# A transformer block's first batch: the prologue by halves of its tokens, its side work in another order, and products of zeros on PE

## The chip, the cores and the metric

One Trainium2 chip, one of its cores. The metric is the device time of one execution in microseconds (us), the median of several runs. Engines are named as in the profile: PE is TensorE (matmul), DVE VectorE, ACT ScalarE, POOL GpSimd, SP SyncE, which here only issues DMAs (transfers).

## What is computed

x has 8 batches of 1024 tokens of width 256, all f32. With `mod = silu(c) @ wmod` cut into six parts (sa, ca, ga, sb, cb, gb) of 256 for each batch:

```python
ga = (2 * (ga >= 0) - 1) * jnp.maximum(jnp.abs(ga), 0.25)
gb = (2 * (gb >= 0) - 1) * jnp.maximum(jnp.abs(gb), 0.25)
h = _layernorm(x, axis=-1) * (1 + ca) + sa
x = x + ga * _L0_attn_ref(h, Wq_w, Wq_b, Wk_w, Wk_b, Wv_w, Wv_b, Wo_w, Wo_b)
h = _layernorm(x, axis=-1) * (1 + cb) + sb
x = x + gb * _L0_ffn_ref(h, W_fc, W_proj)
```

The attention has 16 heads of 16. Its scores go through two softmaxes: an inner one over each causal block of 128 keys, then the ordinary one over all 1024 keys (masked places hold 0 there and still count). The feed-forward part is relu squared between two matrices, and then a count of spikes over five steps.

## The kernel before

**Groups, steps, pieces.** Four heads form a group (g), a batch has four groups, and a group is worked through in nine steps, so there are 36 steps a batch (`PERIOD`) and 288 in all. In a step n PE makes the transposed scores of one unit of 512 queries for each of the four heads (`scores`, L797 and L800) into two alternating banks `score0` and `score1`; ACT takes them with exp (`first_exp`, L1052); sums, their inverses, the second exp and the products with v follow some steps later. The inner softmax subtracts the maximum of each block, which `maxima` makes beforehand: PE computes a tile of 128 x 1024 scores into one of two `ring` banks (L772, L775), DVE reduces it (L1156). The maxima of group 0 are split in two bf16 parts (`split_maxima`, L1170), turned by PE (`turn_maxima`, L785), copied by ACT to `m_sb`, and loaded by SP as rows of `q_st`. One-hot rows of `k_st` pick them.

Everything else is cut into pieces with the kinds T1 (transpose of the normalised x, L682, taken by ACT with the modulation, L980), QK (one projection of 128 features by 512 tokens, L706), V, AT, O, T2, F1 and so on. Tables give each piece its step and its place in it, for batch b+1 `FRONT`, for earlier ones `BACK`: a hand-written order that all engines follow with semaphores. A QK piece is taken twice by ACT (f32 and bf16, L999, L1000), split by DVE or POOL in three operations into three bf16 parts (`split_first`, L1287 to L1291; `finish`, L1459 to L1463), stored by SP to DRAM in three DMAs (`store_parts`, L553) and read back as stacks of 96 rows, `q_st` and `k_st` (L592 for group 0, L564 for the others).

**The prologue,** ahead of step 0, works on batch 0. SP issues its loads in one queue, in the order of L588 and what follows: all of x (`load_x`), c, the constants, all of the modulation weights, the one-hot rows, the four weight matrices and biases. DVE makes the statistics of eight tiles of 128 tokens, ACT the logarithm and the exponential of 1/sqrt, DVE Newton's step and the normalisation (L1280). PE multiplies silu(c) with the columns of wmod (`columns_of`, L868), transposes (T1 0 to 3), projects (QK 0 to 3, of which QK n reads the lower half of the tokens for even n), then makes the bias product (L882), the gates (L887), the second columns, QK 4 to 7, and the first ten of the 18 tiles of maxima of group 0, among them V 0 and V 1. DVE splits QK 0 to 3, makes the gates (L1335 to L1342), the output bias in bf16 parts (L1343 to L1352) and clears the bank `pv` (L1353) before it reduces the first tile. POOL copies the one-hot rows eight times and splits QK 4 to 7. In front of the tiles SP stores the four QK pieces and then loads eight stacks, one each of q and k for each head, with all 1024 tokens (L592).

The first waits of PE and ACT in this order are:

```python
pe.wait_ge(mod_in, 32)
pe.wait_ge(silu, 1)
columns_of(0)
...
act.wait_ge(mod_in, 32)
act.activation(c_e, c_T, ACT.Exp, scale=-1.0).then_inc(mod_exp, 1)
```

`mod_in` counts c and the modulation weights together.

## Time and profile before

| | us |
|---|---|
| median of 3 runs | 2334.8 |
| the runs | 2330.03 to 2336.23 |
| the profiled execution's own time | 2336.34 |
| its span, first to last instruction | 2334.5 |
| PE busy | 2192.1 (94%) |
| DVE busy | 1732.6 (74%) |
| ACT busy | 1510.2 (65%) |
| POOL busy | 1166.3 (50%) |
| mean granted TensorE clock | 0.989 |

The profile's times are counted from the start of the span. A share of busy time is an average over stages; what bounds a stage is read from what was waited for in it.

### The profile page before, as it was taken

The page shows a single profiled execution, that of the slowest core. Times are in us where ns is not written, and L with a number is a line of the kernel's source. Part 1 is how long each engine was busy: PE and PEld are TensorE (multiplying, and loading weights), DVE is VectorE, ACT ScalarE, POOL GpSimd, SP SyncE. Part 2 cuts the span into 40 slices and gives each one's busy share as a digit, 9 for nine tenths or more (in the row PEclk, how much of TensorE's full clock was granted, in tenths as well). Part 3 has the DMA queues.
Part 4 walks back from the last instruction along what each step waited for, and adds up shares of the span by engine and source line. Part 5 has one row for each costly group of instructions (what it writes and reads, how often), then busy time and mean ns, then how long its engine had stood idle before and what let it go on. Part 6 is the DMA issues. An engine that isn't in the chain of part 4 may idle for free.

```text
span 2334.5 us, 47167 instructions
## 1 busy us (share of the span) xinstructions
PE 2192.1 (94%) x19388; PEld 1241.9 (53%) x19388; DVE 1732.6 (74%) x2115; ACT 1510.2 (65%) x2101; POOL 1166.3 (50%) x1126
## 2 busy tenths in 40 slices
PE   6889889999999999999999999999999999989998
PEld 4444344465555555455554555545555555545567
DVE  6787888767787676876778776776877767787466
ACT  2477676766666667676776666766666666667741
POOL 3144134545665456744676257763576544443540
PEclk8999999999999999999999999999999999999999
DMA  5233122211122113111133202231022211101000
GB/s 181 72 107 98 49 55 82 85 48 39 50 68 85 53 35 91 60 51 53 35 91 96 59 9 59 67 109 49 14 65 78 84 35 46 40 16 31 6 28 25
DMA packets 114067, 140.26 MB, mean 60 GB/s; under 512 B 8648, under 2 KB 86760, under 8 KB 113856
## 3 DMA queue, kind: packets, MB, share of 16 engines
q1 hardware_dynamic: 113856, 137.24, 20.7%
q8 instruction: 157, 2.57, 0.5%
q14 instruction: 54, 0.44, 0.1%
HBM read 74.28 MB, written 58.74 MB: 57 GB/s over the span
## 4 chain that ended last, share of the span: by engine, by line
PE 77%; DVE 15%; ACT 3%; DMA 2%; issue 2%; POOL 2%; SPq 1%; ACTq 0%; POOLq 0%
PE pv L822 11%; PE sums L812 9%; PE ring L772 9%; PE score L742 9%; PE score L797 9%; PE sums L754 9%; DVE e L1178 6%; PE score L691 5%; DVE negmax L1156 4%; PE ring L851 4%; PE score L706 3%; PE ring L775 2%; PE score L800 2%; PE score L682 2%; ACT e L1052 2%
## 5 line engine op out<-in xcount | busy, mean ns | idle before, releaser
L1052 ACT ACTIVATE e<-score 128x512 f32<-128x512 f32 x1152 | 670.9, 595 | 400.7 <-PE score L800 220.6
L1178 DVE TENSOR_TENSOR e<-ring,e 128x1024 f32<-128x1024 f32 x576 | 677.5, 1217 | 282.6 <-PE ring L851 281.9
L1156 DVE TENSOR_REDUCE negmax<-ring 128x8 f32<-128x1024 f32 x576 | 679.5, 1220 | 140.5 <-PE ring L775 133.9
L1057 ACT ACTIVATE e<-e 128x2048 f32<-128x2048 f32 x288 | 548.6, 1905 | 3.7 <-DVE e L1178 3.6
L797 PE MATMUL score<-q_st,k_st 112*128 112x512 bf16 (+3 forms) x1536 | 459.7, 331 | 39.2 <-ACT e L1052 22.0
L772 PE MATMUL ring<-k_st,q_st 96*128 96x512 bf16 (+3 forms) x1664 | 389.1, 319 | 53.7 <-DVE e L1178 25.1
L1493 POOL TENSOR_SCALAR r_p<-r_b,ab 128x256 bf16<-128x256 f32 x96 | 88.6, 923 | 531.8 <-DVE r_b L1184 531.8
L822 PE MATMUL pv<-e,v 128*17 128x512 f32 (+3 forms) x3072 | 314.1, 496 | 1.1 <-DVE o_t L1196 1.1
L812 PE MATMUL sums<-e,d_ones 128*32 128x256 f32 x4608 | 304.6, 382 | 1.3
L1472 POOL TENSOR_TENSOR gT<-gT 128x512 f32<-128x512 f32 x112 | 115.9, 1040 | 333.5 <-ACT gT L1025 333.5
L797 PEld LDWEIGHTS score<-q_st,k_st 112*128 112x128 bf16 x1536 | 147.8, 97 | 228.9 <-issue 118.6
L754 PE MATMUL sums<-w_proj,gT 128*128 128x256 f32 x896 | 257.8, 394 | 4.4 <-DVE r_b L1182 3.5
L742 PE MATMUL score<-hT,w_fc 128*128 128x256 f32 x1024 | 244.6, 384 | 2.7 <-ACT e L1052 1.4
L812 PEld LDWEIGHTS sums<-e,d_ones 128*32 128x32 f32 x4608 | 147.6, 111 | 179.4 <-issue 102.8
L772 PEld LDWEIGHTS ring<-k_st,q_st 96*128 96x128 bf16 x1664 | 148.5, 99 | 172.8 <-DVE e L1178 56.3
L775 PE MATMUL ring<-mask_q,id_b 128*128 128x128 bf16 x1024 | 222.2, 222 | 0.0
L742 PEld LDWEIGHTS score<-hT,w_fc 128*128 128x128 f32 x1024 | 189.7, 190 | 35.5 <-ACT e L1052 8.5
L800 PE MATMUL score<-id_b,mask_q 128*128 128x128 bf16 x1024 | 193.3, 221 | 0.0
L754 PEld LDWEIGHTS sums<-w_proj,gT 128*128 128x128 f32 x896 | 150.1, 191 | 32.8 <-DVE r_b L1182 6.6
L1484 POOL TENSOR_SCALAR below<-n 128x512 bf16<-128x512 f32 x104 | 154.9, 1490 | 6.8
L1025 ACT ACTIVATE gT<-score 128x512 f32<-128x512 f32 x112 | 66.9, 597 | 125.3 <-PE score L742 125.3
L775 PEld LDWEIGHTS ring<-mask_q,id_b 128*128 128x128 bf16 x1024 | 100.7, 98 | 52.1 <-issue 3.5
(149 smaller groups left out, 2518.3 us busy)
## 6 DMA issues: line engine op xcount, KB each, us to landing
q_st<-q_parts SPq DMA_DIRECT2D x31, 768.0 KB, 5.9
k_st<-k_parts SPq DMA_DIRECT2D x31, 768.0 KB, 8.6
q_parts<-qk_p SPq DMA_DIRECT2D x30, 384.0 KB, 2.6
k_parts<-qk_p SPq DMA_DIRECT2D x28, 384.0 KB, 2.5
x_in<-in_x SPq DMA_DIRECT2D x8, 1024.0 KB, 5.6
q_parts<-qk_p SPq DMA_DIRECT2D x30, 256.0 KB, 2.9
x_res<-in_x SPq DMA_DIRECT2D x30, 256.0 KB, 4.4
k_parts<-qk_p SPq DMA_DIRECT2D x28, 256.0 KB, 2.9
```

The costliest lines, as they stand in the source:

```text
L742: mm = pe.matmul(ps[:, HALF * i:HALF * i + HALF], w_fc[:, k, P * f:P * f + P], (last_h if r == LB else hT2)[:, k, HALF * c:HALF * c + HALF ...
L754: mm = pe.matmul(sums[:, HALF:HALF + D], gT[:, f, P * i:P * i + P], w_proj[:, f, :], start=(n > NUNIT and f == 0), stop=(f == NF - 1), ski ...
L772: mm = pe.matmul(slot[:, c:stop], q, k_st[0:KROWS, g % 2, hh, c + shift:stop + shift], start=True, stop=not own, skip_group_check=True)
L775: mm = pe.matmul(slot[:, diag:diag + P], id_b[:, :], mask_q[:, :], start=False, stop=True, skip_group_check=True)
L797: mm = pe.matmul(slot[:, c:c + qb - qa], k_st[0:KROWS + MROWS, g % 2, hh, P * j:P * j + P], q_st[0:KROWS + MROWS, g % 2, hh, qa:qb], start ...
L800: mm = pe.matmul(slot[:, c:c + P], mask_q[:, :], id_b[:, :], start=False, stop=True, skip_group_check=True)
L812: mm = pe.matmul(sums[32 * hh:32 * hh + 32, 0:HALF], d_ones[:, 2 * TRI - 1 - row:2 * TRI + 31 - row], e[:, m % ES, hh, HALF * c:HALF * c + ...
L822: mm = pe.matmul(pv[32 * hh:32 * hh + VW, qa - at:qb - at], v1[:, b % 2, j, QH * g + hh, :], e[:, m % ES, hh, c:c + qb - qa], start=start, ...
L1052: act.activation(e[:, n % ES, hh, :], score[SCORE_SLOT["st", n, hh][0]][:, :], ACT.Exp, scale=DK ** -0.5).then_inc(e1_done, 1)
L1057: act.activation(v, v, ACT.Exp).then_inc(e2_done, 1)
L1156: dve.tensor_reduce(negmax[:, at:at + NB // heads, hh:hh + heads].rearrange("p w h -> p h w"), slot[:, :].rearrange("p (h a n) -> p h a n" ...
L1178: dve.tensor_tensor(v, ring[no % 2][:, :].rearrange("p (i n) -> p i n", i=2), v, ALU.mult).then_inc(ring_free, 1)
```

## The change

All of it but one table is in the prologue.

- SP loads the lower half of x, c, the first 512 of the 1536 columns of wmod, the constants, the weights of q and k, and only then the upper half and the rest. ACT waits for c alone.
- The first norm is made by halves (`first_half_norm`), each with its own turn through ACT. The order of pieces becomes T1 0, T1 1, QK 0, QK 2 (lower tokens, q and k), then T1 2, T1 3, QK 1, QK 3.
- PE multiplies zeros 12 times ahead of the columns and 4 times behind T1 1 (`WARM`).
- SP stores QK 0 and QK 2, loads eight half stacks of 512 tokens, stores QK 1 and QK 3 and loads the other eight halves (`first_stacks`). Tiles 0 to 4 of the maxima read lower halves only; tiles 5, 8, 11 and 14 wait for the upper half of one head each. POOL casts one copy of the one-hot rows and SP copies it seven times with two DMAs.
- Bias product, gates and second columns come ahead of QK 4 on PE, in other banks (`sums`, `pv`). QK 4, 5 and 6 stand among tiles 1 to 4, QK 7, V 0 and V 1 behind tiles 5, 6 and 7.
- ACT makes six small copies of constants in place of DVE; POOL makes four steps of the bias in place of DVE, behind its four splits; some memsets of DVE go to its start.
- Waits for gates, second columns and bias move from the front of step 0 to steps 1, 3, 6 and 7.
- In `FRONT`, which serves batches 2 to 7, T1 1 goes from step 1, place 0 to step 1, place 3, and T1 2 from there to step 2, place 1.

```diff
-FRONT = {(2, 3): ('T1', 0), (1, 0): ('T1', 1), (1, 3): ('T1', 2), (5, 0): ('T1', 3), (3, 3): ('QK', 0), (5, 3): ('QK', 1), (6, 0): ('QK', 2), (13, 0): ('QK', 3), (15, 0): ('QK', 4), (16, 3): ('QK', 5), (17, 0): ('QK', 6), (15, 3): ('V', 0), (19, 3): ('QK', 7), (24, 0): ('V', 1), (21, 3): ('V', 2), (29, 0): ('V', 3), (35, 0): ('BH', 0), (35, 3): ('BT', 0)}
+WARM = 12
...
+FRONT = {(2, 3): ('T1', 0), (1, 3): ('T1', 1), (2, 1): ('T1', 2), (5, 0): ('T1', 3), (3, 3): ('QK', 0), (5, 3): ('QK', 1), (6, 0): ('QK', 2), (13, 0): ('QK', 3), (15, 0): ('QK', 4), (16, 3): ('QK', 5), (17, 0): ('QK', 6), (15, 3): ('V', 0), (19, 3): ('QK', 7), (24, 0): ('V', 1), (21, 3): ('V', 2), (29, 0): ('V', 3), (35, 0): ('BH', 0), (35, 3): ('BT', 0)}
...
-PROLOGUE = [("T1", 0, n) for n in range(4)] + [("QK", 0, n) for n in range(8)] + [("V", 0, n) for n in range(2)]
+PROLOGUE = [("T1", 0, 0), ("T1", 0, 1), ("QK", 0, 0), ("QK", 0, 2), ("T1", 0, 2), ("T1", 0, 3), ("QK", 0, 1), ("QK", 0, 3)]
+PROLOGUE += [("QK", 0, n) for n in range(4, 8)] + [("V", 0, n) for n in range(2)]
...
-    steps = [[*PROLOGUE[:12], ("turn", 0, 0), *PROLOGUE[12:]]]
+    steps = [[*PROLOGUE[:11], ("turn", 0, 0), *PROLOGUE[11:]]]
...
-            sp.dma_start(c_T, cT).then_inc(mod_in, 16)
...
+            wmod_rows = wmod.rearrange("(k p) n -> p k n", p=P)
+            sp.dma_start(x_in[:, 0:half, :], x_rows[:, 0, 0:half, :]).then_inc(xin_in, 16)
+            sp.dma_start(c_T, cT).then_inc(c_in, 16)
+            sp.dma_start(wmod_sb[:, :, 0:2 * D], wmod_rows[:, :, 0:2 * D]).then_inc(mod_in[0], 16)
             sp.dma_start(c_sb[:, 0:C_OH], consts[:, 0:C_OH]).then_inc(consts_in, 16)
-            sp.dma_start(wmod_sb, wmod.rearrange("(k p) n -> p k n", p=P)).then_inc(mod_in, 16)
+            for t, w in ((w_q, wqT), (w_k, wkT)):
+                sp.dma_start(t[:, :, :], w.rearrange("(k p) n -> p k n", p=P)).then_inc(qk_weights_in, 16)
+            for n, v in enumerate((bq, bk)):
+                sp.dma_start(b_qk[:, n, :], v).then_inc(qk_weights_in, 16)
+            sp.dma_start(x_in[:, half:NB, :], x_rows[:, 0, half:NB, :]).then_inc(xin_in, 16)
             own = slice(KROWS, KROWS + MROWS)
             sp.dma_start(c_sb[own, C_OH:C_END], consts[own, C_OH:C_END]).then_inc(onehot_in, 16)
-            for t, w in ((w_q, wqT), (w_k, wkT), (w_v, wvT), (w_o, woT)):
+            sp.dma_start(wmod_sb[:, :, 2 * D:6 * D], wmod_rows[:, :, 2 * D:6 * D]).then_inc(mod_in[1], 16)
+            for t, w in ((w_v, wvT), (w_o, woT)):
                 sp.dma_start(t[:, :, :], w.rearrange("(k p) n -> p k n", p=P)).then_inc(weights_in, 16)
-            for n, v in enumerate((bq, bk)):
-                sp.dma_start(b_qk[:, n, :], v).then_inc(weights_in, 16)
...
-            for n in range(4):
+            def first_stacks(part):
+                for par in range(2):
+                    sp.wait_ge(stored[par], 48 * (part + 1))
+                cols = slice(BANK * part, BANK * part + BANK)
+                for hh in range(QH):
+                    for stacked, dram in ((q_st, part_dram[0]), (k_st, part_dram[1])):
+                        sp.dma_start(stacked[0:KROWS, 0, hh, cols],
+                                     dram[0, DK * hh:DK * hh + DK, :, cols].rearrange("d a n -> (d a) n")).then_inc(first_stack[hh], 16)
...
+            for n in (0, 2):
                 store_parts(0, n)
...
+            first_stacks(0)
+            for n in (1, 3):
+                store_parts(0, n)
+            sp.wait_ge(onehot, 1)
+            one_hot = k_st[own, 0, 0, :].unsqueeze(1)
+            sp.dma_start(k_st[own, 0, 1:QH, :], one_hot.to_broadcast([MROWS, QH - 1, S])).then_inc(onehot_copied, 16)
+            sp.dma_start(k_st[own, 1, :, :], one_hot.to_broadcast([MROWS, QH, S])).then_inc(onehot_copied, 16)
+            first_stacks(1)
             sp.wait_ge(gates_made, 1)
             sp.dma_start(gate_dram, gate_sb).then_inc(gates_stored, 16)
-            for n in (4, 5):
-                store_parts(0, n)
             load_maxima(0, range(NB // 2))
             load_x(1)
-            for n in (6, 7):
+            for n in (4, 5, 6, 7):
                 store_parts(0, n)
             def step(n):
...
@@ -760,6 +789,8 @@
                 slot = ring_slot("m", g, k)
                 if g == 0 and k < QH:
                     pe.wait_ge(first_stack[k], 32)
+                elif g == 0 and k in range(FIRST_TILES, FIRST_TILES + 3 * QH, 3):
+                    pe.wait_ge(first_stack[(k - FIRST_TILES) // 3], 64)
...
-            pe.wait_ge(mod_in, 32)
+            pe.wait_ge(zeroed, 1)
+            for _ in range(WARM):
+                pe.matmul(sums[:, :], m_sb[:, 0:P], m_sb[:, 0:BANK], start=True, stop=True)
+            pe.wait_ge(mod_in[0], 16)
             pe.wait_ge(silu, 1)
             columns_of(0)
             pe.wait_ge(ready, 1)
-            for item in PROLOGUE[:4]:
+            for item in PROLOGUE[:2]:
                 piece(item)
-            pe.wait_ge(weights_in, 128)
-            for item in PROLOGUE[4:8]:
+            for _ in range(WARM // 3):
+                pe.matmul(sums[:, :], m_sb[:, 0:P], m_sb[:, 0:BANK], start=True, stop=True)
+            pe.wait_ge(qk_weights_in, 64)
+            for item in PROLOGUE[2:8]:
                 piece(item)
+            pe.wait_ge(weights_in, 64)
...
+            pe.wait_ge(mod_in[1], 16)
             for m in range(2):
...
             columns_of(1)
-            for item in PROLOGUE[8:12]:
-                piece(item)
-            pe.wait_ge(cols_ready, 2)
-            for k in range(BEGIN_TILES):
+            for k in range(FIRST_TILES):
                 maxima(0, k)
-                if k == FIRST_TILES:
-                    turn_maxima(0, range(NB // 2))
-                if k in (FIRST_TILES + 2, FIRST_TILES + 4):
-                    piece(PROLOGUE[12 + (k - FIRST_TILES - 2) // 2])
-            pe.wait_ge(onehot, 1)
+                if k in (1, 3):
+                    piece(PROLOGUE[8 + k // 2])
+            piece(PROLOGUE[10])
+            turn_maxima(0, range(NB // 2))
+            for k in range(FIRST_TILES, BEGIN_TILES):
+                maxima(0, k)
+                if k < FIRST_TILES + 3:
+                    piece(PROLOGUE[11 + k - FIRST_TILES])
+            pe.wait_ge(onehot_copied, 32)
...
-            act.wait_ge(mod_in, 32)
+            act.wait_ge(c_in, 16)
             act.activation(c_e, c_T, ACT.Exp, scale=-1.0).then_inc(mod_exp, 1)
-            act.wait_ge(ready, 1)
-            rstd_guess(0, aggr1, log1, exp1_done, mv1, ln_a, rstd1)
+            rstd_guess(first_no(0), aggr1, log1, exp1_done, mv1, ln_a, rstd1, slice(0, NB // 2))
+            act.wait_ge(consts_in, 16)
+            act.copy(mask_q[:, :], c_sb[:, C_MQ:C_MQ + P])
...
             act.wait_ge(cols_ready, 1)
-            for item in PROLOGUE[:4]:
+            for item in PROLOGUE[:2]:
                 take(item)
-            act.wait_ge(weights_in, 128)
-            for item in PROLOGUE[4:12]:
+            rstd_guess(first_no(0, 1), aggr1, log1, exp1_done, mv1, ln_a, rstd1, slice(NB // 2, NB))
+            act.wait_ge(qk_weights_in, 64)
+            for item in PROLOGUE[2:11]:
                 take(item)
             act.wait_ge(zeroed, 1)
             take_turned(0, range(NB // 2))
-            for item in PROLOGUE[12:]:
+            for item in PROLOGUE[11:]:
                 take(item)
-            act.wait_ge(gates_stored, 16)
-            act.wait_ge(cols_ready, 2)
...
+                if n == 1:
+                    act.wait_ge(cols_ready, 2)
+                if n == 3:
+                    act.wait_ge(bias_step, 5)
+                if n == 6:
+                    act.wait_ge(gates_stored, 16)
...
+            def first_half_norm(half):
+                own = range(half * NB // 2, (half + 1) * NB // 2)
+                dve.wait_ge(xin_in, 16 * (half + 1))
+                for i in own:
+                    ins = stats(x_in, ln_stats, i)
+                ins.then_inc(stats1_done, 1)
+                aggregate(first_no(0, half), stats1_done, ln_stats, mv1, ln_b, aggr1, own)
...
+            dve.memset(negmax[:, :, :], 0.0)
+            dve.memset(one[:, :], 1.0)
+            dve.memset(b_out[:, :], 0.0)
+            dve.memset(m_sb[:, :], 0.0).then_inc(zeroed, 1)
...
+            first_half_norm(0)
...
+            lower, upper = slice(0, NB // 2), slice(NB // 2, NB)
+            newton(first_no(0), aggr1, exp1_done, newton1, mv1, ln_b, rstd1, lower)
+            normalise(first_no(0), range(4), x_in, mv1, rstd1, newton1, xn1[0])
             take_columns(0)
...
+            first_half_norm(1)
+            newton(first_no(0, 1), aggr1, exp1_done, newton1, mv1, ln_b, rstd1, upper)
+            normalise(first_no(0, 1), range(4, NB), x_in, mv1, rstd1, newton1, xn1[1])
+            for n in (0, 2, 1, 3):
                 split_first(n)
...
+            take_columns(1)
+            dve.wait_ge(weights_in, 64)
             dve.tensor_tensor(b_o, pv[0:32, 0:D], b_o, ALU.add).then_inc(bias_step, 1)
-            take_columns(1)
             dve.wait_ge(bias_step, 1)
-            dve.tensor_scalar(b_h, b_o, ab[0:32, 2:3], None, ALU.mult).then_inc(bias_step, 1)
...
-            dve.memset(pv[:, :], 0.0).then_inc(bias_step, 1)
+            dve.wait_ge(cols_ready, 2)
+            dve.memset(pv[:, :], 0.0).then_inc(pv_cleared, 1)
             for k in range(BEGIN_TILES):
                 maxima(0, k)
...
-            for par in range(2):
-                for hh in range(QH):
-                    ins = pool.tensor_copy(k_st[KROWS:KROWS + MROWS, par, hh, :], c_sb[KROWS:KROWS + MROWS, C_OH:C_OH + S])
-            ins.then_inc(onehot, 1)
+            pool.tensor_copy(k_st[KROWS:KROWS + MROWS, 0, 0, :], c_sb[KROWS:KROWS + MROWS, C_OH:C_OH + S]).then_inc(onehot, 1)
             pool.wait_ge(onehot, 1)
-            pool.wait_ge(weights_in, 128)
             pool.wait_ge(split_lo, 4)
             for item in PROLOGUE[8:12]:
                 finish(item)
+            pool.wait_ge(zeroed, 1)
+            pool.wait_ge(bias_step, 1)
+            pool.tensor_scalar(b_h, b_o, ab[0:32, 2:3], None, ALU.mult).then_inc(bias_step, 1)
...
+            pool.wait_ge(bias_step, 4)
+            pool.tensor_tensor(b_out[0:3, :], b_a[0:3, :], b_h[0:3, :], ALU.add).then_inc(bias_step, 1)
```

**Where the rows of the engines moved.** PE's front, as it was (ring and score with the bank's number; behind the brackets the semaphores that are waited for):

```order
L868 MATMUL ring0<-e 128x8 [waits silu,mod_in]
L868 MATMUL ring0<-e 128x8 x7
L682 MATMUL score0<-id_f,x_in 128x128 [waits xn1_first,ready]
L682 MATMUL score0<-id_f,x_in 128x128 x3
L682 MATMUL score1<-id_f,x_in 128x128 [waits xn1_first]
L682 MATMUL score1<-id_f,x_in 128x128 x3
L682 MATMUL score0<-id_f,x_in 128x128 [waits xn1_second,piece_evac]
L682 MATMUL score0<-id_f,x_in 128x128 x3
L682 MATMUL score1<-id_f,x_in 128x128 [waits xn1_second,piece_evac]
L682 MATMUL score1<-id_f,x_in 128x128 x3
L706 MATMUL score0<-hT1,w_q 128x512 [waits piece_evac,weights_in]
```

and as it is now:

```order
L906 MATMUL sums<-m_sb 128x512 [waits zeroed]
L906 MATMUL sums<-m_sb 128x512 x11
L899 MATMUL ring0<-e 128x8 [waits silu,mod_first_in]
L899 MATMUL ring0<-e 128x8 x7
L711 MATMUL score0<-id_f,x_in 128x128 [waits xn1_first,ready]
L711 MATMUL score0<-id_f,x_in 128x128 x3
L711 MATMUL score1<-id_f,x_in 128x128 [waits xn1_first]
L711 MATMUL score1<-id_f,x_in 128x128 x3
L914 MATMUL sums<-m_sb 128x512 x4
L735 MATMUL score0<-hT1,w_q 128x512 [waits piece_evac,qk_weights_in]
L735 MATMUL score0<-hT1,w_q 128x512
L735 MATMUL score1<-hT1,w_k 128x512 [waits piece_evac]
```

The zeros stand in front of the columns, which wait for a first part of the weights, and two projections of the lower half stand where the third transpose stood; they wait for the weights of q and k alone.

SP's queue of loads before:

```order
L543 DMA x_in<-in_x 128x8x256
L575 DMA e<-in_cT 128x16
L576 DMA e<-in_consts 128x480
L577 DMA e<-in_wmod 128x2x1536
L579 DMA e<-in_consts 16x1024
L581 DMA w_q<-in_wqT 128x2x256
L581 DMA w_k<-in_wkT 128x2x256
L581 DMA w_v<-in_wvT 128x2x256
L581 DMA w_o<-in_woT 128x2x256
L583 DMA b_qk<-in_bq 128x2
L583 DMA b_qk<-in_bk 128x2
```

and now:

```order
L589 DMA x_in<-in_x 128x4x256
L590 DMA e<-in_cT 128x16
L591 DMA e<-in_wmod 128x2x512
L592 DMA e<-in_consts 128x480
L594 DMA w_q<-in_wqT 128x2x256
L594 DMA w_k<-in_wkT 128x2x256
L596 DMA b_qk<-in_bq 128x2
L596 DMA b_qk<-in_bk 128x2
L597 DMA x_in<-in_x 128x4x256
L599 DMA e<-in_consts 16x1024
L600 DMA e<-in_wmod 128x2x1024
```

x and the modulation weights (`in_wmod`) each fell into two DMAs, with the constants and the weights of q and k between the parts.

DVE between the last split and the first tile, before:

```order
L1338 SCALAR_TENSOR_TENSOR e<-e 8x512
L1340 TENSOR_SCALAR e<-e 8x512 [waits mod_own]
L1342 SCALAR_TENSOR_TENSOR e<-e 8x512 [waits mod_own]
L1343 TENSOR_TENSOR e<-pv,e 32x256
L1317 COPY modc<-ring1 128x16 [waits mod_product]
L1318 TENSOR_SCALAR modc<-ring1 128x16
L1346 TENSOR_SCALAR e<-e,ab 32x256 [waits bias_step]
L1348 TENSOR_TENSOR e<-e 32x256 [waits bias_step]
L1350 TENSOR_SCALAR e<-e,ab 32x256 [waits bias_step]
L1352 TENSOR_TENSOR b_out<-e 3x256 [waits bias_step]
L1353 MEMSET pv 128x512
L1156 TENSOR_REDUCE negmax<-ring0 128x8 [waits ring_ready]
```

and now:

```order
L1394 SCALAR_TENSOR_TENSOR e<-e 8x512
L1396 TENSOR_SCALAR e<-e 8x512 [waits mod_own]
L1398 SCALAR_TENSOR_TENSOR e<-e 8x512 [waits mod_own]
L1353 COPY modc<-pv 128x16 [waits mod_product]
L1354 TENSOR_SCALAR modc<-pv 128x16
L1401 TENSOR_TENSOR e<-pv,e 32x256 [waits weights_in]
L1404 MEMSET pv 128x512 [waits cols_ready,bias_step]
L1213 TENSOR_REDUCE negmax<-ring0 128x8 [waits ring_ready]
```

The four steps that wait for `bias_step` one after another have left DVE's queue; the copy of the second columns and the sum of the bias changed places.

## Rows read from the trace of the kernel before

**Rows 1.** The page: PE's busy time, and its busy tenths in 40 slices.
```profile
PE 2192.1 (94%) x19388; PEld 1241.9 (53%) x19388; DVE 1732.6 (74%) x2115; ACT 1510.2 (65%) x2101; POOL 1166.3 (50%) x1126
...
PE   6889889999999999999999999999999999989998
```

**Rows 2.** Chain of waits, in order of time: start us, us, what.
```profile
2.29 9.62 DMA e<-in_wmod
```

**Rows 3.** Stages: us, busy of PE, PEld, DVE, ACT, POOL (count), PEclk, DMA share, GB/s.
```profile
5.00:10.00 5.00, 0.00 (x0) 0.00 (x0) 3.58 (x19) 0.00 (x0) 0.00 (x0) 1.00 1.04 368
...
44.00:48.00 4.00, 2.78 (x15) 1.40 (x13) 1.96 (x2) 0.00 (x0) 3.84 (x5) 0.50 1.07 355
```

**Rows 4.** Timeline from 6 to 29 us: start us, us, engine, line, operation [idle before <-releaser].
```profile
6.32 2.71 DVE L1130 BATCH_NORM_STATS2 ln_stats<-x_in 128x6 f32<-128x256 f32 x8 [4.99 <-DMA x_in<-in_x]
...
11.94 0.21 ACT L1071 ACTIVATE e<-e 128x16 f32<-128x16 f32 x1 [9.95 <-DMA e<-in_wmod]
...
13.59 2.67 DVE L1280 TENSOR_SCALAR x_in<-x_in,mv,rstd 128x256 f32<-128x256 f32 x8
...
16.41 3.99 PE L682 MATMUL score<-id_f,x_in 128*128 128x128 f32 x16
...
20.46 4.82 PE L706 MATMUL score<-hT,w_q 128*128 128x512 f32 x8
...
23.66 0.69 ACT L999 ACTIVATE e<-score,b_qk 128x512 f32<-128x512 f32 x1 [2.44 <-PE score L706]
...
25.12 3.60 PE L706 MATMUL score<-hT,w_k 128*128 128x512 f32 x8
...
28.75 0.69 ACT L999 ACTIVATE e<-score,b_qk 128x512 f32<-128x512 f32 x1 [0.45 <-PE score L706]
```

**Rows 5.** Timeline, DVE's splits to its first tiles, and PE's second columns.
```profile
24.96 0.69 DVE L1287 TENSOR_TENSOR qk_p<-e,qk_p 128x512 bf16<-128x512 f32 x1 [3.63 <-ACT qk_p L1000]
...
31.35 1.95 PE L868 MATMUL ring<-e 128*128 128x8 f32 x16
...
33.18 0.67 DVE L1335 COPY e<-ring 8x512 f32<-8x512 f32 x1
...
36.49 0.33 DVE L1346 TENSOR_SCALAR e<-e,ab 32x256 bf16<-32x256 f32 x1
...
40.75 0.48 DVE L1353 MEMSET pv<- 128x512 f32 x1
...
42.40 1.23 DVE L1156 TENSOR_REDUCE negmax<-ring 128x8 f32<-128x1024 f32 x1 [1.16 <-PE ring L775]
...
51.30 0.19 DVE L1170 CAST maxp<-negmax 128x64 bf16<-128x64 f32 x1
```

**Rows 6.** Timeline: SP's stores and stacks, POOL's first split, first tile's product.
```profile
31.24 4.35 SPq L553 DMA_DIRECT2D k_parts<-tok  x6
...
36.60 1.25 POOL L1459 TENSOR_TENSOR x_res<-e,x_res 128x512 bf16<-128x512 f32 x1 [12.20 <-ACT x_res L1000]
...
37.87 0.33 SPq L592 DMA_DIRECT2D q_st<-q_parts  x1
...
41.37 0.43 SPq L592 DMA_DIRECT2D k_st<-k_parts  x1
...
41.59 0.22 PE L772 MATMUL ring<-k_st,q_st 96*128 96x128 bf16 x1 [1.31 <-DMA k_st<-k_parts]
```

**Rows 7.** Timeline: first product of step 0, tiles behind it, first product of group 1.
```profile
60.22 0.38 PE L797 MATMUL score<-q_st,k_st 112*128 112x512 bf16 x1
...
62.12 4.62 DVE L1156 TENSOR_REDUCE negmax<-ring 128x8 f32<-128x1024 f32 x4 [1.68 <-PE ring L772]
...
77.40 0.10 PEld L772 LDWEIGHTS ring<-k_st,q_st 96*128 96x128 bf16 x1
```

**Rows 8.** Timeline at 1551 us: ACT takes a transpose in step 1 of a batch.
```profile
1550.97 0.78 ACT L980 ACTIVATE hT<-score,modc 128x512 f32<-128x512 f32 x1 [1.14 <-PE score L682]
```

More of the change, by code:

```diff
@@ L245, with first_no @@
         RING_NO["o", turned_out(_n)[0], int(turned_out(_n)[1][0] > 0)] = len(RING_NO)
+def first_no(r, half=0):
+    return r + 1 if r else half
 def turns(n):
@@ L939, in step @@
                     turn_maxima(*turns(n))
-            pe.wait_ge(bias_step, 6)
+            pe.wait_ge(gates_made, 1)
             for n in range(LAST):
```

97 lines of the change are left out of this document (40 added, 57 removed).

## The prediction

> **What bounds the kernel now.** I read the page first: PE, which works for the matmuls, is busy 94% of the span, but only 6 tenths of its first slice and 8 of the second [rows 1]. So there is little to gain in the body and something to gain in the first 60 us, which is also where nearly all of the diff lies. Then I read the start of the chain of waits: one transfer, the modulation weights, fills 9.6 us of it [rows 2]. The stage table says what the DMA engines can do: 368 GB/s at the start, 355 GB/s for the stacks, where PE's granted clock is 0.50 [rows 3].
>
> The timeline then gives the dates of the first batch. The first statistic starts at 6.32, when x has landed; ScalarE's first instruction waits until 11.94 for the modulation weights though it reads only c; the normalisation starts at 13.59, the transposes (T1) at 16.41, the projections (QK) at 20.46 [rows 4]. The first four projections are taken by 30.1, and VectorE splits the last of them at about 33.2, where the gate chain begins. It clears pv at 40.75 and reduces the first tile of maxima at 42.40, and the first five tiles are done at 51.30 [rows 5]. SP began the stacks at 37.87 and the first tile's product came 3.7 us later [rows 6]. Step 0 starts at 60.22, and from 62.12 VectorE reduces tile after tile without a gap [rows 7]. From there on each step has the same work in both kernels, so **the date of step 0 is what the change is worth**, if nothing that step 0 to 10 needs comes too late.
>
> **The change, part by part.** I work out new dates for the same events.
>
> *Loads.* x comes in halves, c behind the first, then a third of the modulation weights. Half of x is 0.52 MB, 1.4 us at 368 GB/s, so it lands at 6.32 - 1.4 = 4.9, and c with it. The 0.52 MB of weights for the columns and 0.25 MB of constants follow, at about 6.4 and 7.1. ScalarE now waits for c alone. silu is done at about 5.9; four statistics take 2.71/2 = 1.35, the aggregate some 0.4 (an estimate), and from ScalarE's first instruction to the normalisation it took 13.59 - 11.94 = 1.65, so the first half is normalised from 9.3 to 10.6 (2.67/2 = 1.3) [rows 4]. The two T1 pieces, 1.0 each at the rate of the row (3.99/4), end at 12.6, ScalarE's modulation of 0.78 [rows 8] at 13.4. **The first projection starts at 13.4 instead of 20.46.** The second half of x has landed by 9.9 (1.8 MB more at that rate), and VectorE has it normalised at about 16, while PE does two projections.
>
> *Products of zeros.* Twelve before the columns run from 2.3, when VectorE has cleared their operand, to 7.4 at worst, and four between T1 and QK lie in the time in which PE waits for ScalarE anyway, or cost at most 1 us. In the trace the first eight matmuls of QK took 4.82, the next 3.60 [rows 4]: the first ones ran at 1.2 GHz, the others at 2.4 GHz (their granted clock is printed as 1.00 all the same, so I go by durations). PE had only short products before. I take the full rate from the first projection on, 1.8 a piece. The other end is 3.1 for the first two, 1.3 later each.
>
> *Projections.* Order now: QK 0, QK 2, T1 2, T1 3, QK 1, QK 3. A piece takes PE 1.8 and ScalarE 1.4 (0.69 twice), a split takes VectorE 2.2 (three of 0.69 with their hand-over) [rows 4, 5]. QK 0 is taken at 16.6, QK 2 at 18.4; T1 2 fits at 17.0, T1 3 must wait for QK 2's bank, so QK 1 starts at 19.9, and QK 1 and QK 3 are taken at 23.1 and 24.9. VectorE splits from 16.6 to 21.0 and from 23.1 to 27.5. Before it ended at 33.2.
>
> *Gates and bias on VectorE.* From the gate copy at 33.18 to the clearing of pv at 40.75 and its end passed 8.1 us; four of the bias steps, from 36.49 to 40.75, go to POOL, which saves 4.2 [rows 5]. So 4 us remain: VectorE is free for tile 0 at 31.6, **10.8 before its 42.40**. POOL does these steps behind its four splits. It starts them at about 33.6, 3.7 each (three of 1.25 [rows 6]), ends at 49.3, and the bias at 54.5; ScalarE asks for it only at step 3, behind the 66.4 of step 2 (below). Hidden.
>
> *SP, by halves.* The queue is now: two pieces stored (QK 0, QK 2), wait, 8 half stacks, two stored, two one-hot copies, wait, 8 half stacks. A store is 0.79 MB, 2.2 us at 355 GB/s, and its six issues take SP 4.35/2 [rows 3, 6]. From the split at 21.0: stored at 24.6, 8 issues of 0.49 (37.87 to 41.80 [rows 6]) to 28.5; first head's product 3.7 behind, 28.3. Then stores to 32.3, copies to 33.3, landed at 34.5, 8 issues to 38.4, first head at 38.2. Tile 0 is wanted when VectorE is free at 31.6 and PE has done columns 1 (4.6 us behind QK 3, as from 28.7 to 33.3 [rows 5]), at 28: the stack is in time by 3 us. Tile 5, the first that needs a second half, is wanted at 39.9 (below): in time by 1.7.
>
> *Tiles and pieces.* PE interleaves QK 4 to 6 with tiles 0 to 4; a tile is 1.23 on VectorE. Two banks alternate, so tile 4 waits behind QK 5: VectorE ends it at 38.9 instead of 51.3, and the turn is at 39.5. Then PE bounds: tile 5, QK 7 (after ScalarE has taken QK 6, at 41.0), V 0, V 1 at 1.8 to 1.9 and tiles of 0.8 between them: 39.9 + 1.1 (wait) + 5.5 + 3.2 = 49.6. **Step 0 starts at 49.6, 10.6 before 60.22.** Before, ScalarE still had V 1 to take there and VectorE idled 1.68; now V 1 precedes two tiles, so the steady run of tiles starts at 51.1, 11.0 before 62.12 [rows 7]. Before, this stretch ran at 1.2 GHz (0.50 [rows 3]) after PE had waited for the stacks; now its waits are short and I take 2.4 GHz.
>
> *What comes next.* SP stores QK 7 at 49.3 to 51.2 and loads the stacks of group 1 by 53; behind 3.1 MB of stores and 1 MB of x they land at about 61. The first product of group 1 stood at 77.40 [rows 7] and will stand at 66.4. Slack 5.
>
> *Body.* In each of six batches one T1 moves from step 1 place 0 to place 3, and another to step 2. PE's work is the same. The ends are -0.6 a batch (it fills a wait for VectorE) and +1.9 (ScalarE's 0.78 and the 1.14 it waited are laid bare [rows 8]). I take 0, the near end, as PE and ScalarE alternate between two banks in either place.
>
> **Sum:** 11.0 us less. The profiled execution took 2336.34 with a span of 2334.5; it becomes 2325.3. It stands 1.5 above the median of the runs, so the median goes from 2334.8 to **2323.8**, say 2324, a ratio of 0.995.
>
> Halving the stacks has a rule against it. The trace shows 192 KB loads 0.49 apart that kept the DMA engines at 355 GB/s [rows 3, 6]; no row shows a 96 KB one. The Trainium skill (DMA: Bandwidth & Descriptors, section Bandwidth) says to batch to 1 MiB or more, as smaller transfers get a falling share of the rate, and its table has 138 GB/s at 64 KB. By that, my estimate, the second eight would need 5.7 us of transfer, land 2 to 3 later, and leave 1 to 2 less of the gain: 2325 to 2326.
>
> **Rivals.**
> 1. *The clock stays low.* The zeros end at about 7, the T1 wait until 10.6 leaves PE idle, and the first projections run at 1.2 GHz, +2.6; if the tile stretch does too, V 0, V 1 and QK 7 cost 1.3 each more. Gain 5 to 8, 2327 to 2330. For it: PE is at 0.50 in 44 to 48 after its work had run out before the first tile, 1.31 of it a wait for the stack [rows 3, 6]. Against: more work now stands close together.
> 2. *The second half stacks are late.* SP has 10 more DMAs in this stretch (4.9 us) and the halves move 1 KB runs. If part 1 lands 6 later than I count, tile 5 waits until 44 and the gain is 6 to 7, 2328. It decides once part 1 is over 1.7 late.
> 3. *Slower: the moved T1 lie bare.* Two moved pieces at 1.9 each would cost 3.8 a batch, 23 in six; less 11 that is 2347. It is level at 1.8 a batch and slower by over 0.3% from 3.0. Against: between (1,0) and (2,3) nothing waits for these pieces; projections begin at (3,3).
> 4. *The early part gives nothing*: the splits still end at 33.2, because a wait that I do not see (VectorE now queues both halves of the norm in front of them) takes their place. Then only the bias on POOL is left, 4.2 at tile 0: 2331. Against: ScalarE waited 9.95 for a transfer that it need not have [rows 4].
>
> **Chances.** Forecast, 2320 to 2327: 0.66; a larger gain (POOL no longer slows VectorE, or tiles follow closer), below 2320: 0.06; rival 1: 0.12; rival 2: 0.08; rival 4: 0.05; rival 3: 0.03. A measurement of this kernel tells 0.3%, 7 us, from no change, so the line is at 2327.8. Faster: 0.66 + 0.06 + two thirds of rivals 1 and 2, 0.13 = 0.85; within 0.3%: the rest of these and rival 4, 0.12; slower 0.03. Range: 2318 to 2330.5, which takes in rivals 1 and 2 and the lower bound of the body.
>
> **What would show it.** First projection near 13.4 with 8 matmuls in 3.6; VectorE's first reduction of a tile near 31.6; split of the maxima near 39; step 0 near 49.6 and the run of tiles near 51. PE's granted clock 1.00 between 28 and 50. No wait of a tile for k_st from group 0's second half. The T1 at steps 1 and 2 show no idle time in front of the next score. I am wrong if step 0 comes at 52 or later, if the distance from step 0 to the end changes by over 3 us, or if a wait on k_st stands in step 2.

## The result and the profile after

The changed kernel took 2328.55 us (median), the kernel before 2332.24 in the same job: a ratio of 0.9979, 95% interval 0.9969 to 0.9989. By this ratio it is 4.9 us faster, between 2.6 and 7.2. One of its eleven executions took 3521.42 at a granted clock of 0.564 and is left out of the ratio and of every mean below. The profiled execution of the changed kernel took 2326.88 with a span of 2325.1; that of before had a span of 2334.5, so the two traces differ by 9.4. Why twice as much as the runs is a question of its own, answered below.

The page, its lines on the engines and the slices of PE [rows 1]:

```profile
PE 2187.7 (94%) x19404; PEld 1238.1 (53%) x19404; DVE 1728.4 (74%) x2110; ACT 1512.3 (65%) x2109; POOL 1163.2 (50%) x1123
...
PE   8799889999999999999999999999999999989998
```

PE has the 16 products of zeros more, and its first slice went from 6 to 8 tenths (zeros counted), its second from 8 to 7. The timeline of the first 24 us [rows 4]:

```profile
2.24 5.13 PE L906 MATMUL sums<-m_sb 128*128 128x512 bf16 x12 [2.24 <-DVE m_sb L1370]
...
4.98 0.21 ACT L1116 ACTIVATE e<-e 128x16 f32<-128x16 f32 x1 [2.98 <-DMA e<-in_cT]
...
9.11 1.38 DVE L1337 TENSOR_SCALAR x_in<-x_in,mv,rstd 128x256 f32<-128x256 f32 x4
...
10.64 1.94 PE L711 MATMUL score<-id_f,x_in 128*128 128x128 f32 x8 [1.41 <-DVE x_in L1337]
...
13.99 1.88 PE L735 MATMUL score<-hT,w_q 128*128 128x512 f32 x4
...
15.71 1.88 PE L735 MATMUL score<-hT,w_k 128*128 128x512 f32 x4
...
20.56 3.61 PE L735 MATMUL score<-hT,w_q 128*128 128x512 f32 x4 [0.96 <-ACT hT L1025]
...
23.96 1.97 PE L735 MATMUL score<-hT,w_k 128*128 128x512 f32 x4
```

ACT starts at 4.98 instead of 11.94, and the first projection at 13.99 instead of 20.46. QK 0 and QK 2 take 1.88 each; QK 1 takes 3.61 for the same four matmuls. The table of stages (us; PE, PEld, DVE, ACT, POOL busy; PEclk, the granted clock; DMA share; GB/s), the view of [rows 3], shows 0.59 from 20 to 24, that is, 1.2 GHz for most of the stage:

```profile
16.00:20.00 4.00, 2.68 (x12) 1.30 (x10) 3.44 (x7) 3.54 (x6) 1.03 (x1) 1.00 0.01 2
20.00:24.00 4.00, 3.44 (x5) 1.41 (x6) 1.94 (x3) 0.41 (x1) 0.00 (x0) 0.59 0.80 266
24.00:28.00 4.00, 4.00 (x15) 1.60 (x14) 2.43 (x4) 2.53 (x4) 0.00 (x0) 0.98 0.58 179
...
44.00:48.00 4.00, 4.00 (x21) 2.61 (x20) 1.94 (x2) 1.67 (x3) 3.84 (x4) 1.00 0.18 37
```

PE had been idle a third of the stage before it fell. In 44 to 48 PE is now busy without a gap at 1.00, where before it had 0.50 and waited. Then the timeline of the gates and the first tiles, the view of [rows 5]:

```profile
29.01 0.69 DVE L1348 TENSOR_TENSOR tok<-e,tok 128x512 bf16<-128x512 f32 x1
...
33.18 0.48 DVE L1404 MEMSET pv<- 128x512 f32 x1 [0.18 <-DVE e L1401]
33.57 4.55 DVE L1213 TENSOR_REDUCE negmax<-ring 128x8 f32<-128x1024 f32 x4
...
39.86 1.15 POOL L1510 TENSOR_TENSOR x_res<-e,x_res 128x512 bf16<-128x512 f32 x1 [1.23 <-ACT x_res L1045]
...
40.46 0.61 DVE L1227 CAST maxp<-negmax 128x64 bf16<-128x64 f32 x1
...
41.09 1.15 POOL L1512 TENSOR_TENSOR e<-e,x_res 128x512 f32<-128x512 f32 x1
41.10 1.23 DVE L1229 TENSOR_TENSOR maxp<-negmax,maxp 128x64 bf16<-128x64 f32 x1
...
50.67 0.38 PE L828 MATMUL score<-q_st,k_st 112*128 112x512 bf16 x1
```

Tile 0 is reduced at 33.57 (8.8 earlier), the maxima are split from 40.46 (10.8 earlier), step 0 starts at 50.67 (9.55 earlier). No tile waits for a half stack. What waits is the first product of group 1, for the stack that SP could issue only behind the twelve stores of QK 4 to 7 (chain of waits: start us, us, what; then the timeline) [rows 7]:

```profile
57.99 10.04 DMA k_st<-k_parts
```

```profile
46.70 4.73 SPq L567 DMA_DIRECT2D q_parts<-x_res  x6
...
51.48 5.42 SPq L567 DMA_DIRECT2D k_parts<-hT  x6
...
57.99 0.54 SPq L577 DMA_DIRECT2D k_st<-k_parts  x1
...
68.16 0.22 PE L803 MATMUL ring<-k_st,q_st 96*128 96x128 bf16 x1 [1.56 <-DMA k_st<-k_parts]
```

From step 0 to the end it is 2274.4 us in this trace and 2274.3 in the first of before; more traces, below, do not bear this out.

### The profile page after: what moved, and what is told of

Read it like the earlier page. It is cut to its first block, busy times and chain, and to the rows that moved or that the text cites. A ratio compares the mean times of both kernels' runs of the same rounds, so it can differ in the third digit from the quotient of the medians.

```text
span 2325.1 us, 47218 instructions
## 1 busy us (share of the span) xinstructions
PE 2187.7 (94%) x19404; PEld 1238.1 (53%) x19404; DVE 1728.4 (74%) x2110; ACT 1512.3 (65%) x2109; POOL 1163.2 (50%) x1123
## 4 chain that ended last, share of the span: by engine, by line
PE 73%; DVE 15%; POOL 4%; ACT 3%; DMA 2%; issue 2%; SPq 1%; ACTq 0%; POOLq 0%; DVEq 0%
PE pv L853 10%; PE sums L843 9%; PE ring L803 9%; PE score L771 9%; PE score L828 8%; PE sums L783 8%; DVE e L1235 6%; PE score L720 4%; DVE negmax L1213 4%; PE ring L882 3%; PE score L735 3%; PE ring L806 2%; PE score L831 2%; DMA k_st<-k_parts 2%; PE score L711 2%
```

## The experiments

There are twelve further runs: the two kernels twice more each, and eight edits of the changed kernel. Times are ratios to the kernel before in the same job, with 95% intervals. Beside them stands the mean of the spans, over all jobs: before 2330.8 (111 executions, standard deviation 2.6), the changed kernel 2325.7 (22 executions, 3.0), a difference of 5.1 with an error of 0.7. The dates inside the span come from one trace of each edit and from three of each unedited kernel; step 0 alone spread over 1.9 us in the three of before and over 1.6 in those of the changed kernel.

### Both kernels again, three profiles each

Twice each kernel ran once more, unedited, for further traces; before and changed are compared in one job.

> The kernel before, unchanged, timed as if it were a change. Theory A (the whole gain is the date of step 0, the body is the same and only its clock varies from run to run): ratio 1.000 within 0.0015; its profile has step 0 at 60.2 (within 0.5) and 2274 from there to the end if its mean clock is 0.989, about 2270 if the clock is 0.991. Theory B (the body of the changed kernel is really some 4 to 5 us longer in most runs, and its one profile was lucky): same ratio, and from step 0 to the end again 2274 or less at any clock.

> The changed kernel, unchanged. Theory A: ratio 0.9960 (9 us), step 0 at 50.7 within 0.5, the distance from step 0 to the end within 1 us of that of the kernel before at the same mean clock. Theory B: ratio 0.998 (4 to 5 us) again, and the distance from step 0 to the end 4 to 5 us longer than the kernel before has at the same mean clock.

> The kernel before, unchanged, one more profile. Theory A (both profiled executions of before, spans 2334.5 and 2334.0, stood by chance some 3.6 above the mean of its runs, 2330.7): this one lies anywhere in 2328 to 2334; step 0 at 60.0 to 60.3 again, first product of group 1 at 77.2 to 77.5; where the span differs, it is by single steps of 1 to 2.5 us in intervals between groups. Rival theory B (a profiled execution is systematically longer than a timed one): 2334 again.

> The changed kernel, unchanged, one more profile. Theory A (the gain at step 0 is fixed but for the clock in the first batch): step 0 at 49 to 51, 9 to 11 ahead of before, and the span anywhere in 2322 to 2329, with single steps of 1 to 2.5 us in intervals between groups at other places than in the two profiles so far (18-19 and 25-26 in one). Rival theory B (the changed kernel loses some us of its gain at a fixed place of the body that the two profiles missed): the same interval between groups is longer than before's in all three profiles by more than 1 us.

Measured: the first copy of before 1.0003 (0.9993 to 1.0014), of the changed kernel 0.9981 (0.9971 to 0.9991). The dates in the traces:

| | before | again | third | changed | again | third |
|---|---|---|---|---|---|---|
| tile 0 reduced | 42.40 | 41.66 | 40.95 | 33.57 | 31.61 | 33.33 |
| step 0 | 60.22 | 60.01 | 58.30 | 50.67 | 49.08 | 49.48 |
| step 0 to the stack load of step 36 | 245.4 | 246.7 | 242.8 | 243.4 | 246.5 | 246.5 |
| from there to that of step 270 | 1793.8 | 1793.7 | 1791.3 | 1797.5 | 1792.6 | 1794.6 |
| span | 2334.5 | 2334.0 | 2327.5 | 2325.1 | 2321.8 | 2324.1 |

The third span of before, 2327.5, is 7 shorter than the first with the same program, so a profiled execution isn't longer than a timed one by rule: the first two stood by chance 3.5 above the mean of the runs. What chance does can be read from the traces. Most intervals between the stack loads of consecutive groups agree between traces of one kernel to some hundredths, a few only to some tenths, and single ones are 1.0 to 2.6 longer. Stage rows of the interval of steps 198 to 206, in the first and the second trace of before:

```profile
1547.10:1616.81 69.71, 67.72 (x591) 38.88 (x588) 50.44 (x51) 47.74 (x66) 26.21 (x28) 0.95 0.23 68
```

```profile
1549.80:1617.10 67.30, 64.87 (x591) 38.27 (x588) 50.48 (x51) 47.55 (x66) 26.27 (x28) 1.00 0.24 70
```

The same 591 matmuls, 2.4 us longer, at a granted clock of 0.95. In the changed kernel's first trace the same happens in the interval of steps 162 to 170, and not in its second:

```profile
1258.60:1328.02 69.42, 67.53 (x587) 38.87 (x588) 50.17 (x51) 47.46 (x65) 25.95 (x28) 0.95 0.23 66
```

```profile
1259.81:1326.96 67.15, 64.74 (x590) 38.27 (x588) 50.34 (x51) 47.42 (x66) 26.14 (x28) 1.00 0.24 69
```

The places are not all random. In the eleven traces of the changed kernel and its edits this interval, steps 162 to 171, has a clock of 0.95 in four, and that of steps 225 to 234 has 0.97 in five; in the three of before both have 1.00 each time. The means of these two intervals are 0.5 and 0.8 longer for it. Three traces of before are too few to tell whether the changed kernel runs into this more often.

The same is true of the prologue: QK 1 took 3.61 in the first trace of the changed kernel and 1.96 in the second, which put tile 0 at 33.57 in the one and at 31.61 in the other.

### The stacks whole again

```diff
-            for n in (0, 2):
-                store_parts(0, n)
-            first_stacks(0)
-            for n in (1, 3):
+            for n in (0, 2, 1, 3):
                 store_parts(0, n)
...
-            first_stacks(1)
+            for par in range(2):
+                sp.wait_ge(stored[par], 96)
+            for hh in range(QH):
+                for stacked, dram in ((q_st, part_dram[0]), (k_st, part_dram[1])):
+                    sp.dma_start(stacked[0:KROWS, 0, hh, :],
+                                 dram[0, DK * hh:DK * hh + DK, :, :].rearrange("d a n -> (d a) n")).then_inc(first_stack[hh], 16)
```

> The changed kernel with the stacks of group 0 loaded whole, behind all four stores. Theory (halves let tiles 0 to 4 run under the second half's traffic): tile 0 waits for the stack until about 40, 6 to 7 later than 33.57; part of it comes back, since tile 5 then waits for nothing: step 0 at 54 to 56, 4 to 5 later, timed no faster than the kernel before by more than 2. Rival (VectorE's chain sets everything, the halves do nothing): step 0 within 1 of 50.7.

Measured: 1.0010 (1.0002 to 1.0019), mean span 2333.6, which is 7.9 above the changed kernel (error 0.9) and 2.8 above before. The timeline shows where. The first rows are SP's first stack issues in the changed kernel and here, the third is PE's wait in this one:

```profile
26.04 0.33 SPq L613 DMA_DIRECT2D q_st<-q_parts  x1
```

```profile
33.45 0.33 SPq L616 DMA_DIRECT2D q_st<-q_parts  x1
...
37.16 0.29 PE L793 MATMUL ring<-k_st,q_st 96*128 96x128 bf16 x1 [7.00 <-DMA k_st<-k_parts]
```

Tile 0 is reduced at 38.55, 5.7 later than in the changed kernel's three traces on average, and step 0 comes at 58.45, 8.7 later; the theory had 4 to 5. A part of the rest is PE's clock after the wait, which fell as it had in the kernel before [rows 3]:

```profile
34.00:40.00 6.00, 2.41 (x12) 1.22 (x13) 1.23 (x1) 0.00 (x0) 0.00 (x0) 0.50 0.99 258
```

QK 4, at 40.09, took 3.72 for its four matmuls instead of 1.93. So **without the half stacks nothing of the gain is left:** the kernel is slower than before, though its first projection stands 6 us earlier. That they would give the gain alone, in the old order of the work, is not shown, as the order lets the first half be ready early.

### The loads in their old order

The two DMAs of x come first, then c, the constants, both parts of the modulation weights, the one-hot rows, the weights of q, k, v and o, and the biases last; the order of the work stays by halves.

```diff
             sp.dma_start(x_in[:, 0:half, :], x_rows[:, 0, 0:half, :]).then_inc(xin_in, 16)
+            sp.dma_start(x_in[:, half:NB, :], x_rows[:, 0, half:NB, :]).then_inc(xin_in, 16)
             sp.dma_start(c_T, cT).then_inc(c_in, 16)
...
+            sp.dma_start(wmod_sb[:, :, 0:2 * D], wmod_rows[:, :, 0:2 * D]).then_inc(mod_in[0], 16)
+            sp.dma_start(wmod_sb[:, :, 2 * D:6 * D], wmod_rows[:, :, 2 * D:6 * D]).then_inc(mod_in[1], 16)
```

> The changed kernel with the loads in their old order: x whole, c, constants, both parts of the modulation weights, one-hot rows, the four projection weights and the biases; the order of the work stays by halves. Theory A (the dates of the first batch are what the change is worth): ScalarE's exponential still starts at 5, since it waits for c alone, but the columns wait for the constants and 1.5 MB of modulation weights, to about 12, and the first projection for its weights and for the biases that now stand last, to 16 to 18. Step 0 comes 2 to 4 us later than in the changed kernel (52.5 to 54.5) and the time is by as much nearer to before, ratio 0.9990. Rival theory B (the waits of the first 20 us are given back behind the splits, since VectorE's tiles bound): tile 0's reduction stays within 1 us of 33.6 and the ratio stays at 0.9980.

Measured: 0.9982 (0.9972 to 0.9992), mean span 1.4 above the changed kernel (error 1.1). QK 0 starts at 15.73, tile 0 at 34.71, step 0 at 51.80: 1.8, 1.9 and 2.1 later than the changed kernel's three traces on average. It lies between the two expectations, nearer to the rival's: the load order is worth some 2 us at step 0, of the 9.8. One trace can't fix that number (QK 0 ran slowly here, 2.94, and the wait of DVE for POOL told of in the last section, 1 us, stood in it), and in the time it can't be told from nothing.

### The four bias steps back on DVE

```diff
+            dve.tensor_scalar(b_h, b_o, ab[0:32, 2:3], None, ALU.mult).then_inc(bias_step, 1)
...
-            pool.tensor_scalar(b_h, b_o, ab[0:32, 2:3], None, ALU.mult).then_inc(bias_step, 1)
```

(and the three steps behind it in the same way).

> The changed kernel with the four bias steps back on VectorE, ahead of the clearing of pv. Theory: they take 1.5 alone to 4.2 with POOL at work beside them, tile 0 is that much later (35 to 37.8), step 0 1 to 3 later, as SP's second half stacks leave slack for part. Rival (hidden: PE's pieces among the tiles set step 0): step 0 within 0.5 of 50.7.

Measured: 0.9981 (0.9971 to 0.9990), mean span 0.9 above the changed kernel (error 1.0). Tile 0 at 33.66, which is earlier than expected and 0.8 behind the mean of the changed kernel; step 0 at 52.13, 2.4 behind it, but with QK 5 at 2.80 instead of 1.93 ahead of it. The steps themselves are the lesson; first this kernel, then the kernel before:

```profile
31.54 0.34 DVE L1403 TENSOR_SCALAR e<-e,ab 32x256 bf16<-32x256 f32 x1
31.91 0.41 DVE L1405 TENSOR_TENSOR e<-e 32x256 f32<-32x256 f32 x1
...
33.25 0.48 DVE L1411 MEMSET pv<- 128x512 f32 x1
```

```profile
36.60 1.25 POOL L1459 TENSOR_TENSOR x_res<-e,x_res 128x512 bf16<-128x512 f32 x1 [12.20 <-ACT x_res L1000]
36.86 1.27 DVE L1348 TENSOR_TENSOR e<-e 32x256 f32<-32x256 f32 x1
```

The four steps take 1.7 (31.54 to 33.25) when POOL stands still, and took 4.3 before [rows 5], because POOL began to split at 36.60 in the midst of them: the same addition takes 0.41 in the one and 1.27 in the other.

### Without the zeros, and with more of them

```diff
-WARM = 12
+WARM = 0
```

> The changed kernel without the products of zeros. Theory A: PE runs at 1.2 GHz until well into the projections: columns 3.5 in place of 1.95, T1 as before, QK 0 and QK 2 at 3.1 each in place of 1.88, QK 1 at 3.6 or 1.9; the four zeros' own 1.1 to 1.6 us is saved. Step 0 comes 1 to 3 us later (52 to 53.5), ratio 0.997. Rival (the zeros do not matter, as the date of step 0 is set by VectorE and SP): step 0 at 50.7 within 0.5.

```diff
             for item in PROLOGUE[2:8]:
                 piece(item)
+                if item[0] == "T1":
+                    for _ in range(WARM // 3):
+                        pe.matmul(sums[:, :], m_sb[:, 0:P], m_sb[:, 0:BANK], start=True, stop=True)
```

> The changed kernel with four more products of zeros behind each of T1 2 and T1 3, where PE waits 0.92 and 0.96 for ScalarE. Theory (the clock fell to 1.2 GHz before QK 1 because PE did little between 16 and 20.6): QK 1 takes 1.9 in place of 3.61, VectorE's splits and with them tile 0 are 1.7 earlier (31.9 in place of 33.57), step 0 1.0 to 1.7 earlier. Rival (the fall has nothing to do with the pause): QK 1 still takes 3.6 or the zeros cost their 0.9.

Measured: without zeros 0.9986 (0.9977 to 0.9995), mean span 1.0 above the changed kernel (error 0.8), QK 0 at 3.75 for its four matmuls and step 0 at 51.17; with more 0.9983 (0.9974 to 0.9992), 1.7 above (error 0.9), QK 0 at 3.09. With no zeros the whole first projection ran at 1.2 GHz; with them it took 1.88 to 3.19 in ten traces. That is 0.6 to 1.9 us at one place, from one trace without zeros, and in the time it isn't shown. Zeros aren't needed for it either: in the third trace of before the first eight matmuls of QK took 3.88, where its first had 4.82 [rows 4], both with only the columns and four transposes ahead. More of them between T1 and QK 1 gained nothing: QK 1 ran in 1.95, but so it did in the second and third trace of the changed kernel (1.96) and without any zeros (1.96). The slow QK 1 of the first trace (3.61; 3.28 with the old table, below) doesn't come from the gap ahead of it alone, as the same gap stood in the others.

### The table of the body as before, and the next stack first

```diff
-FRONT = {(2, 3): ('T1', 0), (1, 3): ('T1', 1), (2, 1): ('T1', 2), (5, 0): ('T1', 3),
+FRONT = {(2, 3): ('T1', 0), (1, 0): ('T1', 1), (1, 3): ('T1', 2), (5, 0): ('T1', 3),
...
```

> The changed kernel with the table FRONT of before (T1 1 and T1 2 back at step 1, places 0 and 3, in six batches). Theory A: the same as the changed kernel within 1.5 us, step 0 at 50.7, the body the same. Theory B, in the form that the moved transposes cost the body: 4 to 5 us faster than the changed kernel, ratio 0.996 or less, with less idle time of PE in steps 1 and 2 of a batch.

```diff
             for n in (4, 5, 6, 7):
                 store_parts(0, n)
+            load_stacks(1)
...
-                if n < NUNIT and n % NU == 0 and n // NU + 1 < NG:
+                if 0 < n < NUNIT and n % NU == 0 and n // NU + 1 < NG:
```

> The changed kernel with the stacks of group 1 loaded right behind the first maxima, ahead of x of batch 1 and of the stores of QK 4 to 7. Theory (step 2 waits for this stack, which SP issues at 57.0 behind four stores, and which lands at 68): the first product of group 1 comes right behind V 2, at 66.5 in place of 68.2, its wait of 1.56 is gone, and all later dates are 1.6 earlier; timed 1.6 faster than the changed kernel, if anything. Rival (ScalarE and VectorE's own chain sets step 2 anyway): under 0.5. The stores of QK 4 to 7 come later and delay nothing before group 2.

And both edits together:

> The changed kernel with two things put right: the table of places of the front pieces as before, and the stacks of group 1 loaded ahead of step 0's other work on SP. The two alone gave 0.9976 and 0.9974 where the changed kernel gave 0.9979 to 0.9981. Theory A (the two are separate costs, some 1.5 us of moved T1 over the body and 1.6 us of a wait in step 2): they add, ratio 0.9970, span mean about 2323 to 2324, no wait for k_st in step 2. Rival theory B (the differences among these kernels are chance of the clock): ratio 0.9978 like the others, and intervals between marks of the groups equal to those of the changed kernel in steps 4, 16, 20.

Measured: the old table 0.9976 (0.9967 to 0.9986), mean span 1.6 below the changed kernel (error 0.9); the stack first 0.9974 (0.9965 to 0.9983), 0.8 below (error 0.9); both 0.9967 (0.9955 to 0.9978), mean span 2324.1, 1.7 below (error 1.0) and 6.8 below before (error 0.9). The one trace of the two together has a span of 2327.2, with 4.6 us in three of the single long intervals. The table can be read from the medians of the intervals: with the moved T1 (nine traces) against the old table (two), the first nine steps of a batch take 0.1, 0, 0.2, 0.2, 0.75 and 0.2 longer in the six batches, together 1.4, and the timed pairs lie there too (1.6 and, with the stack first in both, 0.9, with errors of 0.9 and 1.0). That part of the change is a small loss, as far as two traces show it: the largest term is 73.77 against 72.79 and 73.24, and one trace with the moved T1 had 72.73. The wait for k_st is gone with the stack first, but the old table with the wait (0.51) had the same mean, 2324.1, so no gain from it is shown. This is the best of the kernels, and its interval overlaps that of the changed kernel.

## Why the prediction was right and where it missed

**The direction, the mechanism and the date of step 0 held.** Forecast 49.6, measured 50.67, 49.08 and 49.48. Up to the first projection the dates hold to 0.6: 13.4 forecast, 13.99 measured. The upper half of x landed at 12.10 and not at 9.9, which PE's two projections hid. The half stacks were in time, as the sum had it, and the experiment that makes them whole shows that they are what the rest depends on. In the first trace the sixteen 96 KB loads, mostly issued every 0.47 us, landed within 3.5 us of their issue, where the sum counted 3.7, and tile 5 did not wait:

```profile
DMA to landing us min/median/max: 1.9/2.6/3.5
```

On their size the Trainium skill (DMA: Bandwidth & Descriptors, section Bandwidth) has the rule to batch to 1 MiB; the 1 to 2 us estimated from its table did not appear, and the measurement decides. Rivals 2, 3 and 4 are out in the form that they had: no tile waited for a second half (the copies waited 0.7 at tile 0 or 1 for a first half, hidden ahead of VectorE), the moved T1 cost up to 0.75 a batch and not 3.8, and step 0 did come earlier. Of rival 3 a small part was true.

**The size missed by more than half: 11.0 forecast, 4.9 measured.** The measured 2328.55 lies outside the forecast of 2320 to 2327 and where rivals 1 and 2 had put it; the range took them in. Four terms:

1. *The base.* The sum was made from one trace of before and from three runs. Its step 0, 60.22, was the latest of three traces (mean 59.5), so with the changed kernel's mean of 49.7 the gain there is 9.8. Its span was 3.7 above the mean of 111 executions, and the median of the three runs shown, 2334.8, some 2 above that of all. From a base 2 lower the same forecast would have been 2322 against 2328.55 measured: a lucky base hid part of the miss.
2. *"Body: I take 0".* From step 0 to the end the three traces of before have 2272.5 on average, the eleven traces of the changed kernel and its variants 2275.7: 3.2 more, with an error near 2 (the changed kernel's own three have 2273.9). The runs say more: 9.8 at step 0 (error 0.8) and 5.1 in the time (0.7) leave 4.7 lost behind step 0, error 1.0. **This is the step that failed,** and by the prediction's own test, a change of over 3 us from step 0 to the end. The experiments account for part of it. The moved T1 is 1.4. The intervals that begin at steps 63, 144 and 216 are at least 0.2 longer each in all eleven traces, in the two with the old table 0.8 in sum; I have no cause for that. And the clock may have a part: the mean granted clock is 0.991 in the runs of both kernels, though before spent 10 to 14 us at 0.50 ahead of step 0 and the changed kernel some 7. So behind step 0 the changed kernel must have spent some 5 us more at 1.2 GHz (an estimate, with an error of 2), which at the price of the stage rows above (0.95 of 69.71 us is 7 us at 1.2 GHz, and cost 2.4) is near 2 us. The intervals that begin at steps 162 and 225 are one place where it shows. Why the clock falls there, and whether it would in more traces of before, stays open. The whole-stacks kernel speaks for a true cost as well: step 0 came 1.1 earlier than before's, the end 2.8 later in the mean.
3. *The clock (rival 1) came in part.* At full rate from the first projection on, tile 0 was to come at 31.6; the trace in which QK 0 to 3 took 1.88 to 1.96 has 31.61, the other two 33.57 and 33.33, with 1.7 and 1.3 more in one piece of QK. That was taken as one of two ends, and should have been taken as a mixture.
4. *"Which saves 4.2" on DVE* was wrong in its cause. The bias steps were that long only because POOL worked beside them; moved ahead of POOL's splits they would cost 1.7. What the edit bought at tile 0 is at most that. The stretch itself came as forecast, 3.95 from the gate copy to tile 0 against 4 (29.62 to 33.57), as POOL's first split, at 35.01, now stood behind it.

Two smaller terms. The split of the maxima was taken at 0.6 in all, from the 0.19 of [rows 5]; it took 0.61 and 1.23, now beside POOL's splits. The slack of 5 us for group 1's stack was not there: I had only QK 7's three stores left at 49.3, but SP began all twelve stores of QK 4 to 7 at 46.70, behind the maxima and x, and issued them until 56.90, 0.85 each against the 4.35/6 of [rows 6]. The load landed 10.0 after its issue, at 68.0 instead of 61. By my own test, "a wait on k_st stands in step 2", this step was wrong: it stood there in the first trace (1.56) and not in the other two, whose V 2 ran at 1.2 GHz just ahead (3.78 and 3.67) and hid it: the loads landed at 66.6 and 66.8, and V 2 at full rate would have ended at 66.0 and 66.4.

One of the rows was misread: the transpose at 1551 us [rows 8] is a T2 piece of step 18 of its batch, not a T1 of step 1. A batch starts at 1409 us in that trace. So the upper end of the body's cost, +1.9, had no basis.

## What to carry to other kernels

Before a gain of 10 us in 2300 is forecast from one trace, the spread between runs of the unedited kernel has to be known: here its standard deviation was 2.6 us, and the three traces of before differ by 7. Sum from the mean of several, and look for differences at fixed places of the timeline, where chance steps stand out one by one. The same goes for "the rest is unchanged": here a body with the same work took back nearly half of what the first 60 us had gained.

Halving a transfer pays where the consumer needs only a half first, and where the work behind it is ordered so: taking back the load order alone cost some 2 us at step 0, taking back the halves 8.7 (the two overlap, as the whole gain there is 9.8). An engine that is off the critical path (SP with its stores, POOL with its splits) sets what is late next.
